# Non-local attention on one core: row maxima from full-row matmuls in place of two half-row matmuls on staged copies

## The chip, the core and the metric

The kernel runs on one core of a Trainium2 chip. The metric is the device time of one execution in microseconds (us); three runs of the kernel before gave 3858.64 to 3859.38, median 3858.68.

The core has several engines that run at the same time and wait for each other on semaphores: TensorE (PE, with its weight loads shown as PEld), VectorE (DVE), ScalarE (ACT), GpSimd (POOL), and SyncE (SP), which only issues transfers.

## The reference, cut to what matters

Two layers. Layer 0 is a non-local attention over each of two images, layer 1 a windowed attention with a 9x9 depthwise convolution and an MLP. The change touches layer 0 alone:

```
theta = conv1x1(inp, w_theta, b_theta)      # 256 -> 128 channels, on 64x64 pixels
phi   = conv1x1(inp, w_phi, b_phi)
g     = conv1x1(inp, w_g, b_g)
L = 128 * 64                                # 8192 rows of 64 values
th = theta.reshape(B, L, 64); ph = swapaxes(phi.reshape(B, L, 64), 1, 2)
gg = g.reshape(B, L, 64)
attn = softmax(th @ ph, axis=-1)            # 8192 x 8192 for each image
o = (attn @ gg).reshape(B, 128, 64, 64)
out = conv1x1(o, w_out, b_out) + inp
```

## The kernel before, in words

**Operands.** Queries and keys are kept split in bf16 parts. `q1` [128, 8192] holds the high part of the queries in partitions 0 to 63 and the low part in 64 to 127. `kh` holds the high part of the keys twice, in both halves. `q2` holds the high part of the queries again, and in its upper half the negated row maximum (the shift of the softmax); `kl` holds the low part of the keys and a row of ones. So `kh.T q1 + kl.T q2` is the score with its shift, from two matmuls (`score`, L199 and L200).

**Groups and units.** The 8192 queries of an image are taken in 16 groups of 512. A group walks over all keys in 32 units of 256 keys, that is two tiles of 128. In the PE loop (`group`, L235) each unit issues, in this order: the pair of maxima matmuls of a later group (`pair`), the 16 matmuls of `weigh` (probabilities times values, high and low part, L213 and L215), and four score matmuls, which run three units ahead of the weighing (`AHEAD`).

**Maxima.** The softmax needs the maximum of each row before its exponentials, so the raw scores of the next group (from unit 27 on, the one after it; `LEAD` is 5) are computed once more only for their maxima. One pair is two matmuls of 128 queries against 512 keys each, into the two banks of `s_max`; DVE reduces both banks at once to one column of `chunk_max` (`reduce_pair`, L488) and then sets `pair_free`, for which the next pair waits. `s_max` isn't doubled: a pair and its reduction follow each other strictly. 32 pairs make a group's maxima; `negate` (L506) takes the final maximum, `shift_rows` (L223) turns it into a row by matmul, and ScalarE's `write_shift` (L361) writes it into `q2`.

In the kernel before, the pair uses the high part alone, 64 rows deep: the first matmul takes rows 0 to 63 of `qm` and `kh`, the second rows 64 to 127. `qm` (`qm_staged`, [128, 512]) is a copy of the group's high queries in both halves, which ScalarE makes by `stage` (L355): four ACTIVATEs a group, two at unit 20 for the first three query tiles and two at unit 29 for the last. The pairs p = 0 and p = 24 wait for them on `qm_staged_a` and `qm_staged_b`. Group 0 of each image has its maxima made elsewhere (`first_max`, L271), with full-row matmuls on `q1` and `kh`.

**The rest of a unit.** ScalarE turns each scored tile into `probs` by Exp (L346). The low part `probs - high(probs)` is computed by DVE for the first 256 columns (`low_probs`, L494) and by POOL for the other 768, in two instructions of 384 (L434); both read `probs` from SBUF. Once a group come the copy of the accumulators (L368), `sum_parts` and `normalise` on POOL, the output projection on PE before unit 9's weighing (`project_out`, L231), and at unit 10 the residual on DVE (L514). The first group of an image has none of these to do for a group before it.

All order is written out by hand in one stream for each engine; between engines there are only semaphores. SP issues the loads of the residual and the stores of the output, once a group.

Of the kernel before, what the change touches and what calls it, by code (L numbers as in the profile page):

```python
# [6 lines left out]
BF16 = mybir.dt.bfloat16  # L7
ALU = mybir.AluOpType
ACT = mybir.ActivationFunctionType
X = mybir.AxisListType.X  # L10

P = 128
# [5 lines left out]
HALF = W  # L18
CHUNK = 512
ROWS = CHUNK // W  # L20
CHUNKS = PIX // CHUNK
GROUP = 512
QT = GROUP // P
GROUPS = LK // GROUP
# [31 lines left out]
PAIRS_G = QT * KCH // 2  # L56
# [1 line left out]
AHEAD = 3  # L58
SPLIT = 2 * P
PIECE = 3 * P  # L60
STAGE_A = 3 * P
SCORE_BANK = [j % 3 for j in range(TILES - 1)] + [1]

# [5 lines left out]
def nonlocal_part(nc, x, wqk, bqk, wg, wout, vec, ident, x1):  # L70

    with ExitStack() as ctx:
        def sb(name, shape, dt=F32):
            return ctx.enter_context(nc.sbuf_tensor(name, shape, dt))

        def sem(name):
            return ctx.enter_context(nc.semaphore(name))
# [10 lines left out]
        q1 = sb("q1", [P, LK], BF16)  # L88
        q2 = sb("q2", [P, LK], BF16)
        kh = sb("kh", [P, LK], BF16)  # L90
        kl = sb("kl", [P, LK], BF16)
        qm = sb("qm_staged", [P, GROUP], BF16)
        g_sb = sb("g_sb", [P, H, VX], BF16)
        probs = sb("probs", [P, 4, 2 * GROUP])
        p_low = sb("p_low", [P, 4, 2 * GROUP], BF16)
# [12 lines left out]
        s_max = ctx.enter_context(nc.psum_tensor("s_max", [P, 2, 512], F32))  # L108
# [9 lines left out]
        high_done = sem("high_done")  # L118
# [5 lines left out]
        ident_ready = sem("ident_ready")  # L124
        first_scored = sem("first_scored")
        first_free = sem("first_free")
        qm_staged_a = sem("qm_staged_a")
        qm_staged_b = sem("qm_staged_b")
        pair_scored = sem("pair_scored")
        pair_free = sem("pair_free")  # L130
        neg_ready = sem("neg_ready")
# [46 lines left out]
        def _(pe):  # L178
            def pair(b, g, p):

                t, c = p // 8, 2 * (p % 8)
                if p == 0:
                    pe.wait_ge(qm_staged_a, b * (GROUPS - 1) + g)
                if p == PAIRS_G - 8:
                    pe.wait_ge(qm_staged_b, b * (GROUPS - 1) + g)
                pe.wait_ge(pair_free, (b * (GROUPS - 1) + g - 1) * PAIRS_G + p + 1)
                for half in range(2):
                    rows = slice(64 * half, 64 * half + 64)
                    last = nc.tensor.matmul(s_max[:, half], qm[rows, t * P:(t + 1) * P],  # L190
                                            kh[rows, (c + half) * 512:(c + half + 1) * 512], start=True, stop=True)
                last.then_inc(pair_scored, 1)

            def score(b, g, j, fresh=False):
# [40 lines left out]
            def group(b, g, first, following):  # L235

                for u in range(UNITS):
                    p = u + LEAD
                    if p < PAIRS_G and following >= 1:
                        pair(b, g + 1, p)  # L240
                    elif p >= PAIRS_G and following >= 2:
                        pair(b, g + 2, p - PAIRS_G)
                    if u == 9 and not first:
                        project_out(b, g - 1)
                    if u == 0:
                        pe.wait_ge(acc_copied, b * GROUPS + g + 1)
                    weigh(b, g, u)
                    if u == 28 and following >= 1:
                        pe.wait_ge(y_ready, b * GROUPS + g + 1)
                        shift_rows(b, g + 1)  # L250
                    n = u + AHEAD
                    if n == UNITS and following >= 1:
                        pe.wait_ge(shift_ready, b * GROUPS + g + 2)
                    for k in range(2):
                        if n < UNITS:
                            score(b, g, 2 * n + k)
                        elif following >= 1:
                            score(b, g + 1, 2 * (n - UNITS) + k)
# [72 lines left out]
        @block.scalar  # L331
        def _(act):
            for dst, src in ((wqk_sb[:], wqk.rearrange("(k p) o -> p k o", p=P)), (bqk_sb[:], bqk),
                             (wg_sb[:], wg.rearrange("(k p) o -> p k o", p=P)), (wout_sb[:], wout),
                             (vec_sb[:], vec), (ident_sb[:], ident)):
                act.dma_start(dst, src).then_inc(weights_landed, 16)
            act.wait_ge(weights_landed, 16 * LOADS)

            def exponent(b, g, j):

                base = b * GROUPS + g
                u, k = divmod(j, 2)
                act.wait_ge(scored, base * TILES + j + 1)
                if k == 0:
                    act.wait_ge(pv_done, base * UNITS + u + 1)
                nc.scalar.activation(probs[:, u % 4, k * GROUP:(k + 1) * GROUP], sT[:, SCORE_BANK[j]],  # L346
                                     ACT.Exp).then_inc(exped, 1)

            def stage(b, g, cols, after, staged):

                if after is not None:
                    act.wait_ge(pair_scored, (b * (GROUPS - 1) + g - 2) * PAIRS_G + after)
                at = bass.ds(g * GROUP + cols.start, cols.stop - cols.start)
                for half in range(2):
                    last = nc.scalar.activation(qm[64 * half:64 * half + 64, cols], q2[0:HALF, at], ACT.Identity)  # L355
                last.then_inc(staged, 1)

            def write_shift(b, g):

                act.wait_ge(row_done, b * GROUPS + g + 1)  # L360
                nc.scalar.activation(q2[HALF:P, bass.ts(g, GROUP)], misc[HALF:P, :], ACT.Identity).then_inc(shift_ready, 1)  # L361

            def copy_acc(b, g):

                act.wait_ge(pv_done, (b * GROUPS + g + 1) * UNITS + 4)
                act.wait_ge(summed, b * GROUPS + g + 1)
                act.wait_ge(rden_done, b * GROUPS + g + 1)
                nc.scalar.activation(accs[:], acc[:, :, 0:2 * VX], ACT.Identity).then_inc(acc_copied, 1)  # L368

            def group(b, g, first, following):  # L370
                for u in range(UNITS):
                    n = u + 2
                    for k in range(2):
                        if n < UNITS:
                            exponent(b, g, 2 * n + k)
                        elif following >= 1:
                            exponent(b, g + 1, 2 * (n - UNITS) + k)
                    if u == 20 and following >= 2:
                        stage(b, g + 2, slice(0, STAGE_A), PAIRS_G - 8, qm_staged_a)
                    if u == 28 and following >= 1:  # L380
                        write_shift(b, g + 1)
                    if u == 29 and following >= 2:
                        stage(b, g + 2, slice(STAGE_A, GROUP), PAIRS_G, qm_staged_b)
                copy_acc(b, g)

            with act.Fori(0, B) as b:
                with act.Fori(0, CHUNKS) as c:
                    chunk = b * CHUNKS + c
                    for hh in range(ROWS // 2):
                        act.wait_ge(qk_biased, chunk * 4 + hh + 2)  # L390
                        pr = proj[:, hh % 2]
                        cols = bass.ds(c * ROWS * CH + hh * 2 * CH, 2 * CH)

                        def two(t, lo=0, hi=P):
                            return t[lo:hi, cols].rearrange("p (r o) -> p r o", r=2)
                        nc.scalar.activation(two(q1), pr[:, :, 0:CH], ACT.Identity)
                        nc.scalar.activation(two(kh), pr[:, :, CH:2 * CH], ACT.Identity)
                        nc.scalar.activation(two(q2, 0, HALF), pr[0:HALF, :, 0:CH], ACT.Identity).then_inc(high_done, 1)
                    act.wait_ge(g_projected, chunk + 3)
                    nc.scalar.activation(g_sb[:, bass.ts(c, ROWS), 0:W], s_max[:, 0].rearrange("p (r w) -> p r w", w=W),  # L400
                                         ACT.Identity, bias=vec_sb[:, VEC["b_g"]:VEC["b_g"] + 1]).then_inc(g_high, 1)
                act.wait_ge(high_done, (b + 1) * CHUNKS * 4)
                stage(b, 1, slice(0, STAGE_A), None, qm_staged_a)
                stage(b, 1, slice(STAGE_A, GROUP), None, qm_staged_b)
                write_shift(b, 0)
                for j in range(4):
                    exponent(b, 0, j)
                group(b, 0, True, 2)
                with act.Fori(1, GROUPS - 2) as g:
                    group(b, g, False, 2)  # L410
                group(b, GROUPS - 2, False, 1)
                group(b, GROUPS - 1, False, 0)
# [1142 lines left out]
```

## Time and profile before

| | us |
|---|---|
| median of 3 runs | 3858.68 |
| the profiled execution's own time | 3862.53 |
| its span, first to last instruction | 3860.7 |
| mean granted clock of TensorE in it | 0.951 |

| engine | busy us | share of the span |
|---|---|---|
| PE | 3530.5 | 91% |
| DVE | 2550.2 | 66% |
| POOL | 1918.3 | 50% |
| ACT | 1790.9 | 46% |

A timeline row gives the start in us from the start of the span, the duration in us (of all merged instructions together where a row ends in x2 or more), the engine, the line, what it writes and reads, and in brackets how long the engine idled before it and what ended that. Matmuls are pipelined: their durations overlap, and what counts is the distance of their starts.

### The profile page before, as it was taken

The numbers are of one execution on the slowest core, as the hardware profiler recorded it, in microseconds if no ns is written. First come the engines' busy times: TensorE is split into PE (matmuls) and PEld (weight loads), VectorE is DVE, ScalarE is ACT, GpSimd is POOL, SyncE is SP. The second block draws the span as 40 slices with busy tenths as digits, with TensorE's granted clock in tenths as the row PEclk, the third lists the DMA queues.
The fourth block names the chain that finished last, engine by engine and source line by source line (L and its number), as shares of the span: only waits on it lengthen the run. The fifth ranks groups of instructions, "written<-read, shape, count | busy, mean of one in ns | idle before, by whom it ended". The sixth has DMA issues, their size and how long they took to land. (4 is left out here: it accounts for less than half of the span.)

```text
span 3860.7 us, 87411 instructions
## 1 busy us (share of the span) xinstructions
PE 3530.5 (91%) x31060; PEld 2102.8 (54%) x31424; DVE 2550.2 (66%) x3143; ACT 1790.9 (46%) x3118; POOL 1918.3 (50%) x2255
## 2 busy tenths in 40 slices
PE   6899999999998799999999997888885778899999
PEld 4455555555555455555555554555554778344444
DVE  6789999898975789999999984565552003222221
ACT  3455555555554355555555554444443220233332
POOL 1388888888883188888888885222221000000000
PEclk9899999999999899999999998888887889999999
DMA  3100000000001100000000004111114996000000
GB/s 84 36 7 11 5 11 5 11 5 11 6 13 37 36 7 6 11 5 11 5 11 5 11 7 91 45 42 48 48 43 109 202 209 170 27 33 33 33 27 22
DMA packets 313520, 148.42 MB, mean 38 GB/s; under 512 B 272320, under 2 KB 291392, under 8 KB 312384
## 3 DMA queue, kind: packets, MB, share of 16 engines
q1 hardware_dynamic: 306656, 121.05, 13.6%
q10 hardware_dynamic: 6752, 25.91, 2.7%
q8 instruction: 67, 1.10, 0.1%
q14 instruction: 45, 0.37, 0.0%
HBM read 113.36 MB, written 33.55 MB: 38 GB/s over the span
## 5 line engine op out<-in xcount | busy, mean ns | idle before, releaser
L434 POOL TENSOR_TENSOR p_low<-probs 128x384 bf16<-128x384 f32 x2048 | 1737.8, 871 | 581.9 <-ACT probs L346 575.9
L346 ACT ACTIVATE probs<-sT 128x512 f32<-128x512 f32 x2048 | 1112.7, 595 | 855.8 <-PE sT L200 854.4
L488 DVE TENSOR_REDUCE chunk_max<-s_max 128x1 f32<-128x1024 f32 x960 | 1169.2, 1218 | 183.6 <-PE s_max L190 176.0
L213 PE MATMUL acc<-g_sb,probs 128*128 128x129 bf16 x8192 | 873.1, 222 | 5.0 <-POOL p_low L434 4.4
L213 PEld LDWEIGHTS acc<-g_sb,probs 128*128 128x128 bf16 x8192 | 717.1, 97 | 232.4 <-issue 128.9
L215 PE MATMUL acc<-g_sb,p_low 128*128 128x65 bf16 x8192 | 833.2, 193 | 0.0
L200 PE MATMUL sT<-q,kl 128*128 (+1 forms) x2048 | 778.4, 380 | 18.9 <-issue 0.2
L494 DVE TENSOR_TENSOR p_low<-probs 128x256 bf16<-128x256 f32 x1024 | 754.8, 737 | 60.9 <-ACT probs L346 60.8
L215 PEld LDWEIGHTS acc<-g_sb,p_low 128*128 128x128 bf16 x8192 | 731.1, 98 | 11.3
L199 PE MATMUL sT<-q,kh 128*128 (+1 forms) x1698 | 646.2, 381 | 0.3
L190 PE MATMUL s_max<-kh,qm_staged 64*128 64x512 bf16 x1920 | 376.1, 389 | 13.3 <-DVE chunk_max L488 13.3
L190 PEld LDWEIGHTS s_max<-kh,qm_staged 64*128 64x128 bf16 x1920 | 91.9, 93 | 426.8 <-DVE chunk_max L488 400.1
L778 POOL TENSOR_TENSOR window_att<-window_att,window_amax 128x512 f32<-128x512 f32 x64 | 66.7, 1042 | 426.3 <-DVE window_amax L1025 425.1
L1159 PE MATMUL conv<-conv_v_ch,band 128*64 128x128 f32 x2560 | 200.0, 281 | 77.8 <-DMA band<-in_taps 43.3
L199 PEld LDWEIGHTS sT<-q,kh 128*128 128x128 bf16 x2048 | 200.0, 98 | 125.6 <-issue 2.5
L200 PEld LDWEIGHTS sT<-q,kl 128*128 128x128 bf16 x2048 | 201.0, 98 | 121.8 <-issue 1.7
L1159 PEld LDWEIGHTS conv<-conv_v_ch,band 128*64 128x64 f32 x2560 | 196.3, 138 | 81.5 <-issue 81.1
L1356 PE MATMUL mlp_ob<-mlp_hid,fc2w_sb 128*128 128x512 f32 x512 | 235.4, 592 | 0.0
L1169 DVE COPY gz<-conv 128x512 f32 x32 | 22.1, 691 | 260.3 <-PE conv L1159 260.3
L1356 PEld LDWEIGHTS mlp_ob<-mlp_hid,fc2w_sb 128*128 128x128 f32 x512 | 97.3, 190 | 122.5 <-issue 118.9
L1139 ACT ACTIVATE conv_v_ch<-conv_v_sb 128x576 f32 x64 | 73.7, 1200 | 192.0 <-PE conv L1159 161.8
L810 PE MATMUL window_pj<-window_xn,window_qkvw_sb 128*128 128x512 f32 x128 | 104.3, 991 | 53.8 <-ACT window_xn L912 53.8
(105 smaller groups left out, 3220.0 us busy)
## 6 DMA issues: line engine op xcount, KB each, us to landing
band<-in_taps SPq DMA_DIRECT2D x128, 320.0 KB, 5.9
x_ring<-in_x SPq DMA_DIRECT2D x64, 256.0 KB, 3.8
conv_v_sb<-v_scratch ACTq DMA_DIRECT2D x16, 1024.0 KB, 18.7
x_res<-in_x SPq DMA_DIRECT2D x32, 256.0 KB, 2.8
x_scratch<-y SPq DMA_DIRECT2D x32, 256.0 KB, 2.2
window_x_in<-x_scratch SPq DMA_DIRECT2D x16, 512.0 KB, 3.7
v_scratch<-window_vt SPq DMA_DIRECT2D x512, 16.0 KB
o_scratch<-window_o_sb ACTq DMA_DIRECT2D x16, 512.0 KB, 2.9
```

Of the source, the lines that this page charges most:

```text
L190: last = nc.tensor.matmul(s_max[:, half], qm[rows, t * P:(t + 1) * P], kh[rows, (c + half) * 512:(c + half + 1) * 512], start=True, stop=True)
L199: nc.tensor.matmul(sT[:, SCORE_BANK[j]], kh[:, ks], q1[:, qs], start=True, stop=False)
L200: nc.tensor.matmul(sT[:, SCORE_BANK[j]], kl[:, ks], q2[:, qs], start=False, stop=True).then_inc(scored, 1)
L213: nc.tensor.matmul(out, p_high[:, u % 4, cols], g_sb[:, 2 * u + k, :], start=u == 0 and k == 0 and t % 2 == 0, stop=False, skip_group_chec ...
L215: last = nc.tensor.matmul(out[:, 0:W + 1], p_low[:, u % 4, cols], g_sb[:, 2 * u + k, 0:W + 1], start=False, stop=False, skip_group_check=True)
L346: nc.scalar.activation(probs[:, u % 4, k * GROUP:(k + 1) * GROUP], sT[:, SCORE_BANK[j]], ACT.Exp).then_inc(exped, 1)
L434: last = nc.gpsimd.tensor_tensor(p_low[:, u % 4, cols], probs[:, u % 4, cols], p_high[:, u % 4, cols], ALU.subtract)
L488: nc.vector.tensor_reduce(chunk_max[:, p:p + 1], s_max[:].rearrange("p h n -> p (h n)"), X, ALU.max).then_inc(pair_free, 1)
L494: nc.vector.tensor_tensor(p_low[:, u % 4, 0:SPLIT], probs[:, u % 4, 0:SPLIT], p_high[:, u % 4, 0:SPLIT], ALU.subtract).then_inc(low_ready_ ...
L810: last = nc.tensor.matmul(bank[:], qkvw_sb[:, kt, col:col + P], xn[:, kt], start=kt == 0, stop=kt == KT - 1)
L1159: last = nc.tensor.matmul(conv[s % 2][64 * kt:64 * kt + 64, c], band[:, s, kt, c, e], v_ch[:, s % 2, kt, c, :, 2 * e:2 * e + W], start=e = ...
L1356: last = nc.tensor.matmul(ob[ct][:], fc2w_sb[:, ft, ct * P:(ct + 1) * P], hid[:, ft], start=ft == 0, stop=ft == FT - 1)
```

## The change

Both matmuls of a pair now take all 128 rows: `q1` (high and low part of the queries) against `kh` (the high keys in both halves), as `first_max` does. The query address depends on the group and so is held in a register. `qm`, its two semaphores, the copies that ScalarE made, and PE's waits for them are gone. The order of everything else is the same.

```diff
-STAGE_A = 3 * P
-        qm = sb("qm_staged", [P, GROUP], BF16)
-        qm_staged_a = sem("qm_staged_a")
-        qm_staged_b = sem("qm_staged_b")
                 t, c = p // 8, 2 * (p % 8)
-                if p == 0:
-                    pe.wait_ge(qm_staged_a, b * (GROUPS - 1) + g)
-                if p == PAIRS_G - 8:
-                    pe.wait_ge(qm_staged_b, b * (GROUPS - 1) + g)
                 pe.wait_ge(pair_free, (b * (GROUPS - 1) + g - 1) * PAIRS_G + p + 1)
                 for half in range(2):
-                    rows = slice(64 * half, 64 * half + 64)
-                    last = nc.tensor.matmul(s_max[:, half], qm[rows, t * P:(t + 1) * P],
-                                            kh[rows, (c + half) * 512:(c + half + 1) * 512], start=True, stop=True)
+                    last = nc.tensor.matmul(s_max[:, half], q1[:, bass.ds(g * GROUP + t * P, P)],
+                                            kh[:, (c + half) * 512:(c + half + 1) * 512], start=True, stop=True)
                 last.then_inc(pair_scored, 1)
...
-            def stage(b, g, cols, after, staged):
-
-                if after is not None:
-                    act.wait_ge(pair_scored, (b * (GROUPS - 1) + g - 2) * PAIRS_G + after)
-                at = bass.ds(g * GROUP + cols.start, cols.stop - cols.start)
-                for half in range(2):
-                    last = nc.scalar.activation(qm[64 * half:64 * half + 64, cols], q2[0:HALF, at], ACT.Identity)
-                last.then_inc(staged, 1)
...
-                    if u == 20 and following >= 2:
-                        stage(b, g + 2, slice(0, STAGE_A), PAIRS_G - 8, qm_staged_a)
                     if u == 28 and following >= 1:
                         write_shift(b, g + 1)
-                    if u == 29 and following >= 2:
-                        stage(b, g + 2, slice(STAGE_A, GROUP), PAIRS_G, qm_staged_b)
...
-                act.wait_ge(high_done, (b + 1) * CHUNKS * 4)
-                stage(b, 1, slice(0, STAGE_A), None, qm_staged_a)
-                stage(b, 1, slice(STAGE_A, GROUP), None, qm_staged_b)
```

## Rows read from the trace of the kernel before

**Rows 1.** The page, part 1: busy us, share of the span, instructions

```profile
PE 3530.5 (91%) x31060; PEld 2102.8 (54%) x31424; DVE 2550.2 (66%) x3143; ACT 1790.9 (46%) x3118; POOL 1918.3 (50%) x2255
```

**Rows 2.** The page, part 5: busy us, mean ns, idle before and its releaser

```profile
L488 DVE TENSOR_REDUCE chunk_max<-s_max 128x1 f32<-128x1024 f32 x960 | 1169.2, 1218 | 183.6 <-PE s_max L190 176.0
...
L190 PE MATMUL s_max<-kh,qm_staged 64*128 64x512 bf16 x1920 | 376.1, 389 | 13.3 <-DVE chunk_max L488 13.3
```

**Rows 3.** Timeline, PE, first half of a group

```profile
1000.80 0.38 PE L199 MATMUL sT<-q,kh 128*128 x1
...
1001.45 0.38 PE L200 MATMUL sT<-q,kl 128*128 x1
1001.76 0.39 PE L190 MATMUL s_max<-kh,qm_staged 64*128 64x512 bf16 x2
1002.09 0.23 PE L213 MATMUL acc<-g_sb,probs 128*128 128x129 bf16 x1
...
1021.70 0.39 PE L190 MATMUL s_max<-kh,qm_staged 64*128 64x512 bf16 x2
```

**Rows 4.** Timeline, PE, the last group, which has no pairs

```profile
2330.46 0.38 PE L199 MATMUL sT<-q,kh 128*128 128x512 bf16 x1
...
2331.32 0.22 PE L213 MATMUL acc<-g_sb,probs 128*128 128x129 bf16 x1
```

**Rows 5.** Timeline, DVE and POOL, first half of a group

```profile
1000.21 1.23 DVE L488 TENSOR_REDUCE chunk_max<-s_max 128x1 f32<-128x1024 f32 x1 [0.19 <-PE s_max L190]
1001.35 0.46 DVE L494 TENSOR_TENSOR p_low<-probs 128x256 bf16<-128x256 f32 x1
...
1000.70 1.79 POOL L434 TENSOR_TENSOR p_low<-probs 128x384 bf16<-128x384 f32 x2
```

**Rows 6.** Timeline, DVE, the residual at unit 10

```profile
1026.58 0.86 DVE L514 SCALAR_TENSOR_TENSOR y<-misc,vec_sb,x_res 128x256 f32<-128x256 f32 x2
```

**Rows 7.** Timeline, PE, second half of a group and its turn

```profile
1026.63 0.39 PE L190 MATMUL s_max<-kh,qm_staged 64*128 64x512 bf16 x2
...
1054.33 0.38 PE L200 MATMUL sT<-q,kl 128*128 x1
...
1058.32 0.38 PE L200 MATMUL sT<-q,kl 128*128 x1
1058.64 0.39 PE L190 MATMUL s_max<-kh,qm_staged 64*128 64x512 bf16 x2
...
1060.32 0.38 PE L200 MATMUL sT<-q,kl 128*128 x1
1060.97 0.39 PE L190 MATMUL s_max<-kh,qm_staged 64*128 64x512 bf16 x2 [0.27 <-DVE chunk_max L488]
```

**Rows 8.** Timeline, ACT, POOL and DVE, second half of a group

```profile
1054.39 1.09 ACT L346 ACTIVATE probs<-sT 128x512 f32<-128x512 f32 x2 [0.91 <-PE sT L200]
...
1055.56 1.61 POOL L434 TENSOR_TENSOR p_low<-probs 128x384 bf16<-128x384 f32 x2 [0.39 <-ACT probs L346]
...
1056.51 0.94 DVE L494 TENSOR_TENSOR p_low<-probs 128x256 bf16<-128x256 f32 x1
1057.37 1.21 DVE L488 TENSOR_REDUCE chunk_max<-s_max 128x1 f32<-128x1024 f32 x1
...
1059.36 0.17 DVE L506 TENSOR_REDUCE neg_max<-chunk_max 128x4 bf16<-128x32 f32 x1
```

**Rows 9.** Timeline, DVE and PE, the turn after an image's first group

```profile
208.59 0.17 DVE L506 TENSOR_REDUCE neg_max<-chunk_max 128x4 bf16<-128x32 f32 x1
...
208.64 0.39 PE L190 MATMUL s_max<-kh,qm_staged 64*128 64x512 bf16 x2
```

**Rows 10.** Timeline, ACT; then all instructions of L355: ns min/median/max

```profile
1045.33 1.05 ACT L355 ACTIVATE qm_staged<-q 64x384 bf16 x2
...
L355 ACT ACTIVATE qm_staged<-q x120: 299/407/522, 134.6 to 2245.1; 64x384 bf16 x52, 64x128 bf16 x52, 64x384 bf16<-64x384 bf16 x8, 64x128 bf16<-64x128 bf16 x8
L355 ACTq FUSED_REGOPS  x52: 46/48/51, 260.0 to 2244.0; - x52
```

## The prediction, made before the changed kernel was seen

> **What bounds the kernel now.** I began with the page's first part: PE is busy 91% of the span [rows 1]. The change lies only in the attention of layer 0, so the second step was the page's costliest groups: 960 reductions on DVE, one for each pair of chunk maxima, and the 1920 matmuls of those pairs [rows 2]. The third was the timeline of one unit on each engine, at two places of a group of 32 units.
>
> In the first half of a group PE has no pause. Four score matmuls follow each other at 0.216 us; from the last of them to the pair are 0.31 us, and from the pair to the first weighing matmul 0.33, so 0.64 us for what in columns is one score pitch plus one pair pitch [rows 3]. Ten units take 19.94 us, 1.994 each, and the array sets that. Where a group has no pairs (2330 us), five full-row starts show no such widening: 0.86 us for four pitches, 0.215 each [rows 4]. So a pair of half-row matmuls, side by side in time, pays about 0.09 us ahead of itself and 0.11 behind. DVE has time to spare there: its p_low ends at 1001.81, and the next reduction must wait for the pair's matmuls, which end at 1002.15 [rows 3, 5]. Its p_low takes 0.46 us because it slips in between the two POOL subtractions of a unit (1.79 us for both, where they take 1.61 undisturbed) [rows 5, 8].
>
> In the second half of a group another thing binds. After the residual (0.86 us on DVE) [rows 6] the reduction, which the pair of 1026.63 would allow at about 1027.06, starts some 0.3 later; the next p_low comes after POOL's second subtraction has begun and waits it out: 0.94 us in place of 0.45. From then on there is a chain over three units [rows 7, 8]: last score 1054.33, the two exponentials 1054.39 to 1055.48, POOL's subtractions 1055.56 to 1057.17, p_low until 1057.45, reduction 1057.37 to 1058.58, pair 1058.64 (0.06 after), last score three units on at 1060.32. That is 5.99 us, 1.997 a unit: the chain and the array are both the limit, by chance within 0.004 us. Pairs released by DVE start 0.32 after the last score where PE alone would have 0.31. I call the first state open and the second locked. By the starts at 1026.63 and 1058.64 [rows 7], 2.0 apart, 17 pairs of a group are locked. Each of the 28 later groups has 15 open and 17 locked (475 in all, the last one is cut short), and the first group of each batch, which has no residual to do, is open throughout: 484 open. In a locked group the negated maximum (0.17 us) [rows 8] at the turn of the group delays the pair to 0.65 after the last score, 0.34 lost [rows 7]; in an open group the pair next to it, at 208.64, is not moved by it at all [rows 9].
>
> **The change part by part.**
>
> *Pair matmuls.* The two half-row matmuls that ran together become two full-row ones that must follow each other. Open state: three pitches of 0.2155 = 0.647 us from last score to first weighing, against 0.64 now by rows of two digits, of which I take the dearer end, 0.635. +0.012 a unit, 484 x 0.012 = +5.8. The whole extra pitch is nearly paid by the two widenings that go. If they did not go, each pair would cost 0.2155 more; that is the bound above, and the bound below is 3 x 512 columns streamed with no gap, which the same pitch of rows 4 gives: no gain.
>
> *The same in the locked state.* The pair is released by DVE, so its weights are not loaded ahead. Now the first weighing follows 0.33 after the pair's start; then it is two pitches and an unhidden first load. How much the load shows is not in a row of this shape; bounds are 0 and the 0.11 us that a half-row pair shows behind it. I take 0.01: 2 x 0.2155 + 0.01 = 0.44, +0.11 in a chain of three units, so +0.038 a unit (2.035) and 475 x 0.038 = +18.1.
>
> *Entering the locked state.* The pair's second matmul ends 0.11 us later after the last score than now (0.31 + 0.39 = 0.70 against 0.431 + 0.38 = 0.81). Reduction, p_low and residual move with it, and the first late pair issues at 0.42 rather than 0.32, where the new chain wants 0.23. One of the three interleaved chains carries it: between 0 and 0.19 a group, I take 0.1, 28 x 0.1 = +2.8. The wait at the turn stays 0.34.
>
> *Staging copies off ScalarE.* 120 ACTIVATEs with a median of 0.41 us, and 52 register operations of 0.05, go [rows 10]. ACT idles 0.91 us a unit [rows 8], so nearly all were covered. The first two of a group run 1.05 us and end when the next exponentials want to begin [rows 10]: the 17 locked units take 32.01 us for 16 steps, 16 x 1.997 = 31.95, so 0.06 at most is theirs. I take 0.05 a group, 28 x 0.05 = -1.3 (nothing to -1.7). The last pair of copies and those at a batch's start lie in ACT's waiting. PE's waits on the two staging semaphores never came last; pair_free, on the same instruction, stays and is now late by 0.11 more. Behind it in PE's queue stand the weighing and the next scores. No DMA is moved, and SP's queue is untouched.
>
> *Register addresses.* The weight operand gets a group-dependent address, the same for both halves and for eight pairs: some four or five register operations a group. At the 0.05 us of rows 10 that is 7 us over 30 groups if all showed and nothing if they run ahead of the queued matmuls. The scores already stream a register-addressed operand at the full pitch [rows 3]; nothing here shows a register-addressed weight load. Value taken: 0. Above, if a load (0.1 us as recorded) could never be prefetched, 1920 x 0.1 = 192.
>
> *Batch start.* The first four pairs of each batch stand among few others: between 0 and one pitch each (1.7 us in all), I take 1.2.
>
> Sum: 5.8 + 18.1 + 2.8 - 1.3 + 1.2 = +26.6. The profiled execution took 3862.5 us (span 3860.7), so it would take 3889; the median of the runs is 3.85 below it, which gives 3885.3.
>
> **The thin place.** In the open state p_low wins its gap by little: it starts at 1001.35, and POOL's first subtraction began at 1000.70 and takes half of 1.61, so the second is due at 1001.50: a lead of 0.15, and of 0.04 once p_low has moved by 0.11. In the locked state p_low starts at 1056.51, 0.15 after the second was due (1055.56 + 0.80), and loses [rows 5, 8]. The crossover lies between these two; I expect the open state to hold, by a hair.
>
> By the Trainium skill (SBUF — State Buffer, the section on SBUF's two separate sides), the port pair shared by VectorE and GpSimd goes to whichever instruction starts first, for its whole length. By that rule a lead of 0.04 us is enough; the trace agrees at both distances it has.
>
> **The rivals.**
>
> *Locked throughout.* p_low misses the gap in the first half too. Each open unit then costs 2.035 rather than 2.005: 28 x 15 x 0.03 = 12.6, the two first groups 64 x 0.03 + 2 x 0.34 = 2.6, less the 2.8 for entering: +12.4, 3898. For it: the lead. Against it: the turn of the group resets everything each time.
>
> *Open throughout, and so not slower.* If the lag after the residual no longer locked (its place is the p_low after the residual, and it decides where that p_low starts ahead of POOL's second subtraction), a group would lose the 0.34 at the turn, the 0.05 of staging and 17 x 0.003, and gain 32 x 0.012: -0.06 x 28 = -1.7, plus 0.8 for the first groups and 1.2 at the starts: 3859. Against it: the lag was 0.3 and everything before it moves the wrong way.
>
> *The widening stays.* If the 0.31 and 0.33 came from the semaphore wait or from weight loads and not from the half-row form, each pair costs a whole pitch: 3858.7 + 960 x 0.2155 = 4066; unhidden register-addressed loads end in the same region. Against it: the reduction before the pair of 1001.76 ended at 1001.44 [rows 5], 0.32 ahead, where a pair that DVE releases follows in 0.06 [rows 7, 8], and the gap was there all the same. This is also how the change could fail to do what it says.
>
> **How the numbers follow.** Forecast 0.54 (its own range 3880 to 3893), locked throughout 0.25, open throughout 0.08, the widening or loads 0.06, something the rows do not show 0.07. The range runs from 3861, which leaves half of the open case outside, to 3907, which covers the locked case with the entry and the register operations at their upper bounds. Within 0.2% (7.7 us, about what a measurement of this kernel can tell from no change) I put most of the open case, 0.09; faster has only what I do not see, 0.05; slower 0.86.
>
> **What would show it.** Right: pair matmuls 0.2155 apart and the first weighing at 0.65 after the last score in the first half; unit 2.005 there and 2.035 in the second; 17 p_low of 0.9 a group. Locked throughout: p_low near 0.9 everywhere, DVE never idle. Open throughout: p_low near 0.45 and no 0.34 at the turn. Wrong: a gap that remains before a pair although DVE is done, a weight load that starts only after the matmul before it, or ACT starting its exponentials at another distance from the scores than 0.06 us.

## The result

The changed kernel takes 3852.39 us (median of 14 runs) against 3859.91 us for the kernel before on the same chips: ratio 0.9981, 95% interval 0.9973 to 0.9989. It is faster by 0.2%, where I forecast 3885 and gave "faster" a chance of 0.05. The profiled execution's span is 3851.4 us, 9.3 less than before; 5.4 of these lie before the last pair of the attention (2302.7 and 2297.3 us), the rest in layer 1, which the change doesn't touch and which differs by as much between executions.

The page of the changed kernel, parts 1 and 5, for the lines that answer to [rows 1] and the first of [rows 2], with the low part on DVE (L468) added:

```profile
PE 3551.8 (92%) x31424; PEld 2252.4 (58%) x31424; DVE 2337.2 (61%) x3143; ACT 1747.5 (45%) x2998; POOL 2052.3 (53%) x2255
...
L462 DVE TENSOR_REDUCE chunk_max<-s_max 128x1 f32<-128x1024 f32 x960 | 1174.2, 1223 | 390.1 <-PE s_max L180 384.3
...
...
L468 DVE TENSOR_TENSOR p_low<-probs 128x256 bf16<-128x256 f32 x1024 | 509.8, 498 | 62.5 <-ACT probs L336 62.3
```

Two lines tell what happened. DVE's p_low takes 0.50 us in the mean; before it was 0.74 (754.8 us busy in 1024 instructions). And the reductions wait 390 us for their pair where they waited 184 [rows 2]: DVE has time to spare almost everywhere. All but a few units of the second half are open too. This is the outcome of the second of my rivals, the one that I gave 0.08.

One unit in the first half of a group, PE's timeline, which answers to [rows 3]:

```profile
1003.58 0.38 PE L190 MATMUL sT<-q,kl 128*128 x1
1003.80 0.59 PE L180 MATMUL s_max<-kh,q 128*128 128x512 bf16 x2
1004.23 0.22 PE L203 MATMUL acc<-g_sb,probs 128*128 128x129 bf16 x1
...
1004.93 0.38 PE L189 MATMUL sT<-q,kh 128*128 x1
```

From last score to first weighing are 0.65 us in three equal pitches: the gaps around the pair are gone, as forecast. The sixteen weighing matmuls take 0.70 us, and they took 0.71 before, so the unit is 1.997 us and not 2.005.

Now the second half, just after the residual, on DVE, POOL, ACT and PE in turn. It answers to [rows 6 to 8]:

```profile
1022.75 0.87 DVE L488 SCALAR_TENSOR_TENSOR y<-misc,vec_sb,x_res 128x256 f32<-128x256 f32 x2
1023.53 1.21 DVE L462 TENSOR_REDUCE chunk_max<-s_max 128x1 f32<-128x1024 f32 x1
1024.67 0.87 DVE L468 TENSOR_TENSOR p_low<-probs 128x256 bf16<-128x256 f32 x1
...
1026.59 0.95 DVE L468 TENSOR_TENSOR p_low<-probs 128x256 bf16<-128x256 f32 x1
...
1028.60 0.41 DVE L468 TENSOR_TENSOR p_low<-probs 128x256 bf16<-128x256 f32 x1
...
1025.65 1.61 POOL L408 TENSOR_TENSOR p_low<-probs 128x384 bf16<-128x384 f32 x2 [0.40 <-ACT probs L336]
1027.82 1.88 POOL L408 TENSOR_TENSOR p_low<-probs 128x384 bf16<-128x384 f32 x2 [0.56 <-ACT probs L336]
...
1028.61 1.09 POOL L408 TENSOR_TENSOR p_low<-probs 128x384 bf16<-128x384 f32 x1
...
1026.66 1.08 ACT L336 ACTIVATE probs<-sT 128x512 f32<-128x512 f32 x2 [1.08 <-PE sT L190]
...
1024.43 0.38 PE L190 MATMUL sT<-q,kl 128*128 x1
1024.80 0.60 PE L180 MATMUL s_max<-kh,q 128*128 128x512 bf16 x2
```

The row at 1028.61 is the second of the two subtractions merged in the row at 1027.82, by itself. The kernel before, at the same place on PE:

```profile
1028.31 0.38 PE L200 MATMUL sT<-q,kl 128*128 x1
1028.63 0.39 PE L190 MATMUL s_max<-kh,qm_staged 64*128 64x512 bf16 x2
```

In the changed kernel the reduction after the residual ends at 1024.74, 0.31 us after the last score, so the pair starts 0.37 after the last score and not 0.216: 0.15 us late. In the kernel before the reduction ended 0.26 after the last score (1027.37 + 1.21 = 1028.58, as in each locked unit of [rows 7, 8]) and the pair was due at 0.31 anyway, so it started at 0.32: 0.01 late.

Two p_low are long, as they were before. But with the late pair everything behind it slips: the exponentials of 1026.66 wait 1.08 us and not 0.91, and POOL starts at 1027.82, 2.17 after its last start and not 2.0. The second long p_low, at 1026.59, had come 0.16 us behind POOL's second subtraction. The third p_low comes only 2.01 after it, so POOL's slip of 0.17 just makes up for the 0.16: p_low and POOL's second subtraction now start together, 1028.60 and 1028.61 by two digits. p_low gets in and takes 0.41 us, and the subtraction takes 1.09 where 0.83 is usual. From there on the group is open, and the 0.34 us at the turn [rows 7] don't occur. In the kernel before nothing slipped, and each p_low came behind POOL's second subtraction, by 0.11 to 0.22 us and mostly 0.15 to 0.18, until the group ended.

This opening hangs on a thin margin. In all 28 later groups p_low's record starts less than 0.02 us ahead of the subtraction's, in most of them 0.003 ahead, and each time p_low gets in. The experiment with the short residual below shows how far behind it would have failed.

Groups can be measured from turn to turn, by the start of the pair of one unit and of the same unit 32 on, here in the changed kernel:

```profile
914.45 0.59 PE L180 MATMUL s_max<-kh,q 128*128 128x512 bf16 x2
...
979.61 0.59 PE L180 MATMUL s_max<-kh,q 128*128 128x512 bf16 x2
```

65.17 us (65.13 to 65.17 over all later groups; 65.16 in these two rows), against 65.41 for the kernel before:

```profile
852.38 0.39 PE L190 MATMUL s_max<-kh,qm_staged 64*128 64x512 bf16 x2
...
917.80 0.39 PE L190 MATMUL s_max<-kh,qm_staged 64*128 64x512 bf16 x2
```

In each image 13 such lengths fall by 0.245 us. The first one, which begins in the image's first group, rises by 0.17 (64.97 to 65.14): it was open before and now holds a late pair. Together that is 6.0 us of the 7.5 measured, and the ratio's interval reaches from 4 to 10 us. TensorE's granted clock is 1.00 in both kernels over these rows (852 to 918 us), so the clock has no part in it. Within an execution the length of the later groups is steady to 0.01 us or little more, where the 14 executions of each kernel spread over 7 and 12 us, so the experiments below are read by both.

What remains in the sum of a group is the projection, before unit 9's weighing. From the pair ahead of it to the next pair are 1020.64 - 1017.79 = 2.85 us, where in the kernel before it was 1024.64 - 1021.70 = 2.94:

```profile
1017.79 0.59 PE L180 MATMUL s_max<-kh,q 128*128 128x512 bf16 x2
1020.64 0.59 PE L180 MATMUL s_max<-kh,q 128*128 128x512 bf16 x2
```

So, for each group: the wait at the turn -0.34; the bump of the copies and the locked units' excess -0.11; the projection -0.09; the unit 32 x 0.0035 = +0.11; the one late pair +0.15. That is -0.28 by terms and -0.24 measured; the terms are read from rows of two digits.

### The profile page after: what moved, and what is told of

Same layout as the page of the kernel before. It is cut to its first block and busy times, and to the rows that moved or that the text cites. A ratio compares the mean times of both kernels' runs of the same rounds, so it can differ in the third digit from the quotient of the medians.

```text
span 3851.4 us, 87643 instructions
## 1 busy us (share of the span) xinstructions
PE 3551.8 (92%) x31424; PEld 2252.4 (58%) x31424; DVE 2337.2 (61%) x3143; ACT 1747.5 (45%) x2998; POOL 2052.3 (53%) x2255
## 5 line engine op out<-in xcount | busy, mean ns | idle before, releaser
L408 POOL TENSOR_TENSOR p_low<-probs 128x384 bf16<-128x384 f32 x2048 | 1871.8, 937 | 442.3 <-ACT probs L336 356.3
L203 PE MATMUL acc<-g_sb,probs 128*128 128x129 bf16 x8192 | 862.4, 221 | 5.0 <-POOL p_low L408 4.4
L203 PEld LDWEIGHTS acc<-g_sb,probs 128*128 128x128 bf16 x8192 | 739.4, 98 | 132.1 <-POOL p_low L408 13.3
L189 PE MATMUL sT<-q,kh 128*128 (+1 forms) x2048 | 778.9, 380 | 0.0
L180 PE MATMUL s_max<-kh,q 128*128 128x512 bf16 x1920 | 574.9, 381 | 7.1 <-DVE chunk_max L462 7.1
L468 DVE TENSOR_TENSOR p_low<-probs 128x256 bf16<-128x256 f32 x1024 | 509.8, 498 | 62.5 <-ACT probs L336 62.3
L180 PEld LDWEIGHTS s_max<-kh,q 128*128 (+1 forms) x1920 | 166.1, 97 | 264.2 <-DVE chunk_max L462 206.6
```

What stands on the lines that cost most here:

```text
L180: last = nc.tensor.matmul(s_max[:, half], q1[:, bass.ds(g * GROUP + t * P, P)], kh[:, (c + half) * 512:(c + half + 1) * 512], start=True, ...
L189: nc.tensor.matmul(sT[:, SCORE_BANK[j]], kh[:, ks], q1[:, qs], start=True, stop=False)
L203: nc.tensor.matmul(out, p_high[:, u % 4, cols], g_sb[:, 2 * u + k, :], start=u == 0 and k == 0 and t % 2 == 0, stop=False, skip_group_chec ...
L408: last = nc.gpsimd.tensor_tensor(p_low[:, u % 4, cols], probs[:, u % 4, cols], p_high[:, u % 4, cols], ALU.subtract)
L468: nc.vector.tensor_tensor(p_low[:, u % 4, 0:SPLIT], probs[:, u % 4, 0:SPLIT], p_high[:, u % 4, 0:SPLIT], ALU.subtract).then_inc(low_ready_ ...
```

## The experiments

**Matmul form or staging copies?** Two kernels part the change.

The first, against the kernel before, has the full-row pairs and keeps the copies, semaphores and waits:

```diff
-                    rows = slice(64 * half, 64 * half + 64)
-                    last = nc.tensor.matmul(s_max[:, half], qm[rows, t * P:(t + 1) * P],
-                                            kh[rows, (c + half) * 512:(c + half + 1) * 512], start=True, stop=True)
+                    last = nc.tensor.matmul(s_max[:, half], q1[:, bass.ds(g * GROUP + t * P, P)],
+                                            kh[:, (c + half) * 512:(c + half + 1) * 512], start=True, stop=True)
```

> The full-row pairs of the changed kernel, with the staging copies, their semaphores and PE's waits kept (nothing reads the copies any more). Theory A (the gain is of the matmul form: the open state now survives the residual): p_low stays near 0.41 us in the second half of a group as it does in the changed kernel, a group takes 65.17 us plus at most 0.1, and the time is 0.1 to 0.2% below the kernel before. Rival B (the copies on ScalarE at unit 20 were what kept the locked state): p_low of 0.9 us returns in the second half of the groups, a group takes 65.4 or more, and the time is that of the kernel before or above.

The second, against the changed kernel, has half-row pairs and no copies. Its query address is constant, and rows 64 to 127 of `q1` hold the low part, so its maxima are not those of its rows; the work is the same:

```diff
-                    last = nc.tensor.matmul(s_max[:, half], q1[:, bass.ds(g * GROUP + t * P, P)],
-                                            kh[:, (c + half) * 512:(c + half + 1) * 512], start=True, stop=True)
+                    rows = slice(64 * half, 64 * half + 64)
+                    last = nc.tensor.matmul(s_max[:, half], q1[rows, t * P:(t + 1) * P],
+                                            kh[rows, (c + half) * 512:(c + half + 1) * 512], start=True, stop=True)
```

> Half-row pairs as before, but no staging copies and no register address: they read the first group's queries straight from q1, so the maxima of the later groups are not those of their rows; all else is as before. Theory A: the groups stay locked in their second half (17 p_low of 0.93 us), the 0.34 us at the turn stays, and only the bump of some 0.05 us at unit 20 goes: a group takes 65.36 where the kernel before has 65.41, and the time is 1 to 2 us below it, within noise. Rival B: without the copies the groups open, a group takes about 65.0, and the time is some 12 us below.

With the copies kept: 3853.35 us, ratio 0.9985 (0.9976 to 0.9994). Without them, on half rows: 3859.16 us, ratio 1.0007 (0.9996 to 1.0019). p_low in part 5 of the page and one group's length in the timeline, full rows with copies:

```profile
L493 DVE TENSOR_TENSOR p_low<-probs 128x256 bf16<-128x256 f32 x1024 | 513.3, 501 | 61.9 <-ACT probs L345 61.7
...
848.53 0.59 PE L189 MATMUL s_max<-kh,q 128*128 128x512 bf16 x2
...
913.69 0.59 PE L189 MATMUL s_max<-kh,q 128*128 128x512 bf16 x2
```

and half rows without copies:

```profile
L469 DVE TENSOR_TENSOR p_low<-probs 128x256 bf16<-128x256 f32 x1024 | 753.7, 736 | 61.6 <-ACT probs L337 61.4
...
852.14 0.39 PE L181 MATMUL s_max<-kh,q 64*128 64x512 bf16 x2
...
917.51 0.39 PE L181 MATMUL s_max<-kh,q 64*128 64x512 bf16 x2
```

65.16 and 65.37 us. The whole gain comes with the matmul form. Taking the copies away alone gives 0.04 us a group, some 1 us in all, which the whole time is too coarse to show, and in the open state nothing.

**Is it the lag after the residual?** The residual's two instructions are parted, in the kernel before and in the changed one (`residual` now takes the list of the instructions that it does):

```diff
                     if u == 10 and not first:
-                        residual(b, g - 1)
+                        residual(b, g - 1, (0,))
+                    if u == 12 and not first:
+                        residual(b, g - 1, (1,))
```

> The kernel before, with the residual's two instructions apart: the first at unit 10, the second at unit 12. Theory A (one lag of 0.3 us after the residual starts the locked state, and the locked state costs the 0.34 us at the turn, 0.05 by the copies and 17 x 0.0035): 0.43 us on DVE at a time fits into its 0.35 us of waiting with a lag under 0.1, every p_low takes under 0.6 us, a group takes 64.95, and the time is 12 to 13 us (0.3%) below the kernel before. Rival B (the second half is locked by something else): the same 17 long p_low, a group at 65.4, no gain.

> The changed kernel with the residual's two instructions apart, at units 10 and 12. Theory A: the one late pair after the residual (0.155 us late in the changed kernel) is on time, two long p_low go, a group takes 65.0 where the changed kernel has 65.17, and the time is 4 to 5 us below the changed kernel's, about 0.3% below the kernel before. Rival B: DVE has less to spare here than before (its reduction starts 0.11 us later after the last score), so each half of the residual makes a pair late by itself and the gain is nothing or a loss.

Measured, in this order: 3846.03 us, ratio 0.9972 (0.9960 to 0.9984), and 3847.03 us, ratio 0.9972 (0.9960 to 0.9984). The same views, the kernel before with the residual parted:

```profile
L494 DVE TENSOR_TENSOR p_low<-probs 128x256 bf16<-128x256 f32 x1024 | 518.1, 506 | 62.3 <-ACT probs L346 62.3
...
912.18 0.39 PE L190 MATMUL s_max<-kh,qm_staged 64*128 64x512 bf16 x2
...
977.12 0.39 PE L190 MATMUL s_max<-kh,qm_staged 64*128 64x512 bf16 x2
```

and the changed kernel with the residual parted:

```profile
L468 DVE TENSOR_TENSOR p_low<-probs 128x256 bf16<-128x256 f32 x1024 | 483.8, 472 | 62.4 <-ACT probs L336 62.4
...
911.79 0.59 PE L180 MATMUL s_max<-kh,q 128*128 128x512 bf16 x2
...
976.79 0.59 PE L180 MATMUL s_max<-kh,q 128*128 128x512 bf16 x2
```

Groups of 64.94 and 65.00 us, against the 64.95 and 65.0 expected. That every p_low takes under 0.6 us did not come true: two a group still take 0.8, beside GpSimd's `o_sum` and `o_grp`, as they do in every kernel here. The kernel before needs no change of its pairs to be open; once both are open throughout, the half-row form is even 0.06 us a group ahead. Both versions lie below both kernels in the median; against the changed kernel the intervals of the ratios overlap (0.9973 to 0.9989), and the group's length is the firmer sign.

**Does more work make it faster, and less slower?** If a locked group is opened by a pair that comes late enough, then a longer residual must help the kernel before, and a shorter one must hurt the changed kernel. This is where the theory parts from "the full-row form can't lock". The longer residual:

```diff
-                last.then_inc(y_ready, 1)
+                nc.vector.scalar_tensor_tensor(
+                    spare[:], misc[:, QT * W:QT * W + 80],
+                    vec_sb[:, VEC["b_out"] + 1:VEC["b_out"] + 2], x_res[:, 1, 0:80], ALU.add, ALU.add).then_inc(y_ready, 1)
```

> The kernel before with more work on DVE: a third instruction of 80 columns (about 0.25 us) after the two of each residual, whose result nothing uses. Theory A (the locked state is left when one pair is so late that PE, and with it the exponentials and POOL, slip by more than the 0.15 us by which p_low misses its gap): the pair after the residual comes 0.2 to 0.25 us late instead of 0.01, two p_low are still long, from the third on they are at 0.45, the 0.34 us at the turn goes, and a group takes 64.94 + 0.22 + 0.05 = 65.2 where the kernel before has 65.41: 28 x 0.2 = 6 us faster with more work. Rival B (a locked group stays locked once p_low has missed its gap, and the changed kernel owes its open groups to the form of its pairs alone): the extra work is paid in full, a group takes 65.6, 6 us slower.

The shorter one, in the changed kernel (`y` is set to zero once at the start, cut here):

```diff
+                n = (QT * W, 120)
                 for ct in range(KT):
                     last = nc.vector.scalar_tensor_tensor(
-                        y[:, ct], misc[:, ct * QT * W:(ct + 1) * QT * W],
-                        vec_sb[:, VEC["b_out"] + ct:VEC["b_out"] + ct + 1], x_res[:, ct], ALU.add, ALU.add)
+                        y[:, ct, 0:n[ct]], misc[:, ct * QT * W:ct * QT * W + n[ct]],
+                        vec_sb[:, VEC["b_out"] + ct:VEC["b_out"] + ct + 1], x_res[:, ct, 0:n[ct]], ALU.add, ALU.add)
```

> The changed kernel with less work on DVE: the second instruction of each residual does 120 of its 256 columns (the other columns of the output stay undone), some 0.14 us less. Theory A (same as for the kernel with the longer residual): the reduction is late by 0.15 instead of 0.29 us, p_low still misses its gap by 0.1, but the pair is late by only 0.02, too little a slip to reopen it; so the second half of the group locks, and then each unit costs 2.03 and the turn 0.34: a group takes 65.9 to 66.1 where the changed kernel has 65.17, 20 us or more slower with less work. Rival B (the full-row form can't be locked): the late pair is on time, a group takes 65.0, 4 us faster than the changed kernel.

More work: 3852.98 us, ratio 0.9978 (0.9969 to 0.9987), faster. Timeline of DVE, POOL and PE after the residual, and a group's length:

```profile
894.32 0.28 DVE L518 SCALAR_TENSOR_TENSOR spare<-misc,vec_sb,x_res 128x80 f32<-128x80 f32 x1
...
895.66 0.73 DVE L495 TENSOR_TENSOR p_low<-probs 128x256 bf16<-128x256 f32 x1
...
897.45 0.93 DVE L495 TENSOR_TENSOR p_low<-probs 128x256 bf16<-128x256 f32 x1
...
899.44 0.41 DVE L495 TENSOR_TENSOR p_low<-probs 128x256 bf16<-128x256 f32 x1
...
898.71 1.83 POOL L435 TENSOR_TENSOR p_low<-probs 128x384 bf16<-128x384 f32 x2 [0.60 <-ACT probs L347]
...
895.27 0.38 PE L201 MATMUL sT<-q,kl 128*128 x1
895.79 0.39 PE L191 MATMUL s_max<-kh,qm_staged 64*128 64x512 bf16 x2
...
915.72 0.39 PE L191 MATMUL s_max<-kh,qm_staged 64*128 64x512 bf16 x2
...
980.88 0.39 PE L191 MATMUL s_max<-kh,qm_staged 64*128 64x512 bf16 x2
```

The pair starts 0.52 after the last score, 0.21 late; two long p_low follow, POOL has slipped (it idles 0.60 and not 0.38), and the third p_low is short, 0.05 us ahead of POOL's second subtraction. Group: 65.16 us, 0.25 less than without the extra work. This is the changed kernel's course of events, on half-row pairs.

Less work: 3872.37 us, ratio 1.0026 (1.0017 to 1.0035), slower than the kernel before, and by 0.45% than the changed one. Part 5's line and the timeline of DVE and PE:

```profile
L468 DVE TENSOR_TENSOR p_low<-probs 128x256 bf16<-128x256 f32 x1024 | 699.8, 683 | 61.9 <-ACT probs L336 61.9
...
835.76 0.72 DVE L489 SCALAR_TENSOR_TENSOR y<-misc,vec_sb,x_res 128x256 f32<-128x256 f32 x2
...
837.54 1.01 DVE L468 TENSOR_TENSOR p_low<-probs 128x256 bf16<-128x256 f32 x1
...
837.44 0.38 PE L190 MATMUL sT<-q,kl 128*128 x1
837.68 0.60 PE L180 MATMUL s_max<-kh,q 128*128 128x512 bf16 x2
...
854.03 0.59 PE L180 MATMUL s_max<-kh,q 128*128 128x512 bf16 x2
```

The pair after the residual is 0.24 after the last score, 0.02 late, as expected; the next three p_low come 0.10, 0.15 and 0.14 us behind POOL's second subtraction, the group locks, and 8 units then take 16.35 us, 2.04 each. So full-row pairs can be locked, and a locked unit has the length that the prediction gave it.

The expectation was too high in one thing: not every group stays locked to its end. 17 of the 28 do, and such a group takes 66.05 us from turn to turn; 11 open on the way and take 65.4. The mean is 65.77.

The record shows what parts the two kinds. In 26 of the groups the eighth pair after the residual starts 0.36 us after the last score, 0.14 late, and the third p_low from there starts close behind POOL's second subtraction. Where it starts 0.011 to 0.016 us behind, it still gets in (0.41 us, at 592.28 for one, 0.012 behind) and the group opens: 11 groups. Where it starts 0.016 to 0.025 behind, it takes 1.08 to 1.09 us (at 657.68 for one, 0.023 behind) and the group stays locked: 15 groups. By these records the line lies at 0.016 us behind; the changed kernel, 0.003 us ahead in most of its groups, is 0.02 us from it. Why one group falls on this side of the line and the next on that was not settled.

**What does the register address cost?** The pairs of the changed kernel with a constant address:

```diff
-                    last = nc.tensor.matmul(s_max[:, half], q1[:, bass.ds(g * GROUP + t * P, P)],
+                    last = nc.tensor.matmul(s_max[:, half], q1[:, t * P:(t + 1) * P],
```

> The changed kernel with a constant query address in the pairs (every group's maxima are taken from the first group's queries). Theory A (the register address costs nothing on the path): the weight loads of the pairs, which in the changed kernel are issued 0.08 us ahead of their matmul when DVE releases them, look the same, a unit takes 1.997, a group 65.17, the time is that of the changed kernel within 2 us. Rival B: the register operations or a slower form of the weight load keep the unit 0.003 longer than before; a constant address gives 1.994 a unit, a group 65.05, 3 to 4 us faster.

3853.73 us, ratio 0.9982 (0.9973 to 0.9991), the same as the changed kernel. The group takes 65.11 us (65.12 in the rows below), 0.05 less, between the two expectations:

```profile
850.08 0.59 PE L180 MATMUL s_max<-kh,q 128*128 128x512 bf16 x2
...
915.20 0.59 PE L180 MATMUL s_max<-kh,q 128*128 128x512 bf16 x2
```

In the changed kernel most weight loads of a pair are issued 0.08 us ahead of their matmul, but some only with it, with nothing that they wait for (two units in the weight loads' timeline):

```profile
1003.72 0.18 PEld L180 LDWEIGHTS s_max<-kh,q 128*128 x2 [0.25 <-DVE chunk_max L462]
...
1005.80 0.11 PEld L180 LDWEIGHTS s_max<-kh,q 128*128 x2 [0.34 <-issue]
```

These units are 0.01 us longer. In twelve later groups of the first image such late loads stand at pairs 0, 8, 16 and 24, where the query tile and with it the register's value changes, and at pairs 5 and 17; with the constant address only the one at pair 17 is left. All in all the address costs 28 x 0.05 = 1.4 us.

**Where does the widening come from?** The kernel before with one half-row matmul a pair:

```diff
                 for half in range(2):
+                    if half:
+                        continue
                     rows = slice(64 * half, 64 * half + 64)
...
+            nc.vector.memset(s_max[:, 1], 0.0)
```

> The kernel before with the second half-row matmul of each pair left out (one bank of the maxima stays at zero), so PE streams one half-row matmul where it had two at once. Theory A (the widening comes with the half-row form, ahead and behind, however many there are): from the last score to the first weighing matmul remain 0.63 to 0.64 us. Rival B (it comes from two weight loads that must be issued at once after DVE's release): one load less narrows it by 0.03 to 0.1 us. Rival C (two half-row matmuls don't overlap in full): 0.53 or less.

It ran once, in 3863.08 us, and is read by PE's timeline alone:

```profile
1003.98 0.38 PE L202 MATMUL sT<-q,kl 128*128 x1
1004.29 0.39 PE L192 MATMUL s_max<-kh,qm_staged 64*128 64x512 bf16 x1
1004.61 0.23 PE L215 MATMUL acc<-g_sb,probs 128*128 128x129 bf16 x1
```

0.31 and 0.32 us, 0.63 in all, as with two. In the open state the second half-row matmul is free, and the 0.2 us of widening come with a change of form, however many matmuls it holds. By the Trainium skill (TensorEngine Tiling (Array Packing), Key Properties) a change of tiling mode drains TensorE; the trace agrees, with 0.09 us going in and 0.11 coming out.

## Why the prediction was wrong

*The pair, open state* (+0.012 a unit): right for the pair, 0.634 to 0.647 us from last score to first weighing (medians over 144 open units). The unit grew by less, 0.0035, since the weighing behind a full-row pair is 0.01 us shorter; the projection, once a group, is 0.09 shorter. I had taken what follows the first weighing matmul as unchanged. It isn't: the first weighing matmul's weights are loaded 0.21 us ahead of it behind a full-row pair (1004.02 against 1004.23), and 0.01 ahead behind a half-row pair (1002.08 against 1002.09).

*The pair, locked state* (2.035 us a unit): right in size, 2.04 in the kernel with the short residual, but the changed kernel has no such units to apply it to.

*Entering the locked state* is the step that failed. It read "between 0 and 0.19 a group, I take 0.1" and priced a late pair as a loss alone. The late pair came much as said (0.37 after the score; I had 0.42), and cost 0.15. But it also moves PE, ScalarE and POOL back, by 0.16 to 0.17 us, just the 0.16 by which p_low misses its gap there, and two units later p_low is in time. I had worked out the locked state as a state that can sustain itself, which it can, and didn't follow the first three units to see whether this kernel would arrive in it. The 18.1 us for 475 locked units and the 9.5 us (28 x 0.34) at the turns, which I had left in both kernels, hung on that: 27.6 of the 34 us between the change forecast (+26.6) and the one measured (-7.5). The kernels with longer and shorter residual show it from both sides. How near the changed kernel stands to staying locked was not foreseen either: 0.15 us less work on DVE is enough for it.

*The thin place* was right in kind: in the open units of the changed kernel p_low starts 0.02 us ahead of POOL's second subtraction (I had 0.04) and still takes the gap. By the Trainium skill (SBUF — State Buffer, the section on SBUF's two separate sides) the shared port pair goes to whichever instruction starts first; the trace agrees, with 0.41 us for a p_low that is 0.02 ahead and 1.01 us for one that is 0.10 behind (after the short residual); the starts on record part the two only to within 0.016 us, since a p_low that much behind can still get in.

*The rival "open throughout"* had the right outcome, 3859 against 3852 measured, and the wrong ground against it: "everything before it moves the wrong way" looked at DVE's lag alone, where what decides is DVE's lag less what PE slips. Its condition wasn't met either: the lag after the residual still makes two long p_low, and the group opens behind them. Its price missed the unit's smaller growth (32 x 0.0085 = 0.27 us a group) and the projection (0.09), and left out the late pair (0.15).

*Staging copies* (-1.3 us): right, with half rows 0.04 us a group. *Register addresses* (0, up to 7 us): 1.4. *Batch start* (+1.2): no run shows it; the stretch from an image's first pair to its 21st takes 41.0 to 43.2 us in the profiled executions, and either kernel has a short and a long one. *The widening stays*: refuted, it went.

## What to carry to other kernels

Where a chain over several engines runs as long as the engine that seems to be the bound, follow a disturbance for as many units as the chain is long, unit by unit and on every engine, before saying in which state the loop ends: a state that can sustain itself is not yet one that is reached. A short burst of extra work on an engine with little to spare is worth parting; here that gave 0.3%, no less than the change itself. Matmuls of 64 rows beside full-row ones pay for the change of form, so packing two of them gains only what is left.

## What the runs showed of the hardware

- One change to half-row matmuls and back costs 0.09 + 0.11 us, with one or with two matmuls inside; two full-row matmuls of 512 columns in place of two packed half-row ones add 0.013 us from the matmul before them to the one behind.
- VectorE's subtraction on 256 columns takes 0.41 us when it gets in between two GpSimd ones, and up to 1.1 when it comes after the second has begun. By the records of the kernel with the short residual the line lies at 0.016 us behind: 0.41 us up to there, 1.08 from there on.
- Adding 0.28 us of VectorE work once a group made the kernel 0.2% faster; taking 0.15 us away made the changed kernel 0.45% slower.
- A weight load with a register address is at times not issued ahead of its matmul, mostly where the register's value has changed, at 0.01 us each.
